# Order of work in a fused attention and expert kernel: Tanh after the first query copies, a token turn before values, an output projection before a feature turn, one output transfer a slot later

### What does this kernel compute?

```python
x = x + tanh(g_xattn[0]) * xattn(layernorm(x), ctx_768, Wq, Wk, Wv, Wo, bo)
x = x + tanh(g_ffn[0]) * ffn(layernorm(x), ln_gamma, ln_beta, router_w, gate_up_w, down_w)

# xattn: 16 heads of 64, 154 context keys of width 192
q, k, v = x @ Wq, context @ Wk, context @ Wv
out = softmax(q k^T * 64**-0.5) v
return out @ Wo + bo

# ffn: 8 experts, the best 2 for each token, hidden width 512
xf = layernorm(x) * gamma + beta
p = softmax(xf @ router_w.T);  dense_gate = top-2 of p
for e in experts:
    xe = xf * dense_gate[:, e];  gate, up = split(xe @ gate_up_w[e].T)
    out += (silu(gate) * up) @ down_w[e].T
return x + out
```

### Which lines change?

Five edits. (1) 50 warming matmuls in place of 58. (2) ScalarE takes its wait for the small inputs and the two Tanh to behind the four first query copies. (3) The second group's tokens are turned on TensorE behind the second slot's scores and ahead of the last two of `values`, and the copies of that turn (`high_part`, `low_part` of part 0) are taken out of slot 0 and put ahead of it. (4) Where the features are turned in an odd slot (iterations 1 and 2, slot 9), the output projection of that slot comes ahead of the turn. (5) The sync engine sends the last attention output at step 11, not 10.

```diff
-            WARMING = 58
+            WARMING = 50
...
-                    if j == NA - 1:
+                    if j == NA:
                         send_output(NI - 1)
...
                         attend(i, u - 1)
+                    turning = not first and u == turn_unit(i) and u % 2 == 1
+                    if turning:
+                        project_half(i, u, (u % UPT) // 2)
                     if not first:
                         route_step(i, u)
...
-                    if u % 2 == 1 and not (first and u < UPT):
+                    if u % 2 == 1 and not turning and not (first and u < UPT):
                         project_half(i, u, (u % UPT) // 2)
...
                 for u in range(2):
                     for _ in scores(0, u):
                         pass
+                    if u == 1:
+                        group_job(1, 1, 0, JOB_BANK, lambda: pe.wait_ge(s["proj_sb"][4], 1))
                     values(1, (2 * u, 2 * u + 1))
-                group_job(1, 1, 0, JOB_BANK, lambda: pe.wait_ge(s["proj_sb"][4], 1))
...
-                    if w in JOB_READ and not (last and u >= 8):
+                    if w in JOB_READ and not (first and u == 0) and not (last and u >= 8):
                         high_part(g, JOB_READ[w], JOB_BANK, (u // 8 + 1) % 2)
...
+                for k in range(1, 5):
+                    high_part(0, k, FIRST_BANK, 0)
                 act.wait_ge(s["small_in"], 96)
                 nc.scalar.activation(tgx[:, :], gx[:, :], ACT.Tanh)
                 nc.scalar.activation(tgf[:, :], gf[:, :], ACT.Tanh).then_inc(s["tanh"], 1)
-                for k in range(1, 5):
-                    high_part(0, k, FIRST_BANK, 0)
                 for u in range(2):
                     for _ in exps(0, u):
                         pass
+                high_part(1, 0, JOB_BANK, 1)
...
-                    if w in JOB_READ and not (last and u >= 8):
+                    if w in JOB_READ and not (first and u == 0) and not (last and u >= 8):
                         low_part(g, JOB_READ[w], JOB_BANK, (u // 8 + 1) % 2)
...
                     if u == 0:
                         normalise(0, 1)
+                    else:
+                        low_part(1, 0, JOB_BANK, 1)
                     for m in (2 * u, 2 * u + 1):
                         value(1, m)
```

### What does the profiler show before the change?

One profiled execution on the slowest core, in us unless ns is written; L12 is line 12 of the kernel. 1 busy time (PEld: TensorE's weight loads), 2 busy tenths in 40 slices (PEclk: granted clock), 3 DMA queues, 4 the chain that ended last, 5 costly groups with the idle time before them and its releaser, 6 DMA issues.

```text
span 540.4 us, 12012 instructions
## 1 busy us (share of the span) xinstructions
PE 507.4 (94%) x3736; PEld 472.4 (87%) x3736; DVE 339.0 (63%) x810; ACT 290.6 (54%) x881; POOL 216.7 (40%) x243
## 2 busy tenths in 40 slices
PE   9999999999999999999998789989889999999992
PEld 7798999999999999999998677777768888888881
DVE  6856676677768778587686777588745553333330
ACT  4437666656555666455656565676336654444341
POOL 6361100306504469318374177326423423332332
PEclk9999999999999999999999999999999999999998
DMA  8800000599991011000023076564396733333421
GB/s 202 271 3 1 1 1 2 177 297 285 293 295 46 0 39 49 29 0 10 31 80 97 0 206 203 131 137 107 87 236 168 147 60 52 50 59 60 60 26 24
DMA packets 50835, 54.37 MB, mean 101 GB/s; under 512 B 8864, under 2 KB 47264, under 8 KB 50784
## 3 DMA queue, kind: packets, MB, share of 16 engines
q1 hardware_dynamic: 43632, 44.38, 28.7%
q0 software_dynamic: 7152, 9.33, 11.3%
HBM read 24.12 MB, written 29.58 MB: 99 GB/s over the span
## 4 chain that ended last, share of the span: by engine, by line
PE 65%; DVE 9%; DMA 6%; issue 5%; SPq 5%; ACT 3%; POOL 3%; DVEq 2%; POOLq 2%; ACTq 0%
PE bank L919 13%; PE bank L742 9%; PE bank L704 8%; PE bank L688 8%; PE bank L939 7%; PE bank L766 7%; PE bank L718 4%; PE bank L929 2%; PE bank L751 2%; DMA rw<-in_router_wT_dram 2%; DMA out_dram<-yq,tok 1%; DVE nmax L1217 1%; PE bank L862 1%; DMA expert_queue<-rows,row_at 1%; PE bank L785 1%
## 5 line engine op out<-in xcount | busy, mean ns | idle before, releaser
L1027 ACT ACTIVATE probs<-bank,nmax 128x154 f32<-128x154 f32 x256 | 98.5, 396 | 80.3 <-DVE nmax L1217 80.3
L605 POOL DMA_INDIRECT out_dram<-yq,tok x39 | 61.8, 1584 | 118.6 <-ACT yq L1105 70.5
L742 PE MATMUL bank<-vdiag,pT 128*128 128x128 f32 (+2 forms) x640 | 78.9, 270 | 1.4 <-DVE pT L1388 0.7
L742 PEld LDWEIGHTS bank<-vdiag,pT 128*128 128x128 f32 (+1 forms) x640 | 76.5, 192 | 2.2 <-DVE oT_lo L1241 1.2
L1217 DVE TENSOR_REDUCE nmax<-bank 128x2 f32<-128x308 f32 x128 | 57.0, 476 | 33.0 <-PE bank L704 32.8
L919 PE MATMUL bank<-gu_hi,xqT_hi 128*128 (+1 forms) x156 | 67.9, 435 | 0.0
L919 PE MATMUL bank<-gu_lo,xqT_hi 128*128 (+1 forms) x156 | 61.4, 394 | 0.0
L919 PE MATMUL bank<-gu_hi,xqT_lo 128*128 (+1 forms) x156 | 61.2, 393 | 0.0
L1584 DVE TENSOR_TENSOR hidT_lo<-bank,hidT_hi 128x512 fp32r<-128x512 f32 x39 | 26.9, 690 | 46.9 <-ACT hidT_hi L1098 46.6
L1579 DVE TENSOR_TENSOR hid<-hid,bank 128x512 f32<-128x512 f32 x39 | 26.8, 687 | 43.9 <-PE bank L919 43.3
L1027 ACT ACTIVATION_READ_ACCUMULATOR probs<-bank,nmax 128x1 f32 x256 | 53.1, 208 | 0.0
(11 more groups left out here) (213 smaller groups left out, 1347.6 us busy)
## 6 DMA issues: line engine op xcount, KB each, us to landing
expert_queue<-zrow SPq DMA_DIRECT2D x8, 2184.5 KB, 23.4
gu_raw<-in_gate_up_wT_dram SPq DMA_DIRECT2D x16, 512.0 KB, 4.3
xq<-expert_queue SPq DMA_DIRECT2D x39, 128.0 KB, 2.9
dn_raw<-in_down_wT_dram SPq DMA_DIRECT2D x8, 512.0 KB, 4.4
x<-in_x_dram SPq DMA_DIRECT2D x4, 512.0 KB, 13.3
out_dram<-out SPq DMA_DIRECT2D x8, 256.0 KB, 4.4
wq_raw<-in_L_xattn_Wq_dram SPq DMA_DIRECT2D x1, 1024.0 KB, 12.0
wo_raw<-in_L_xattn_Wo_dram SPq DMA_DIRECT2D x1, 1024.0 KB, 10.7
```

Source lines behind the costliest of these rows:

```text
L605: nc.gpsimd.indirect_dma_start(out[:, :], bass.IndirectOffsetOnAxis(tok[j % (2 * RT)][:, 0:1], 0), yq[p][:, :], None, compute_op=ALU.add). ...
L742: last = nc.tensor.matmul(at[:, col0 + j0 * DH:col0 + j0 * DH + n], pT[u % 2][0:rows, b, :], v, start=(b == 0), stop=(b == NBLK - 1), skip ...
L1027: last = nc.scalar.activation(probs[u % 4][:, j * NKB:(j + 1) * NKB], S_BANK[hf][:, m * NKB:(m + 1) * NKB], ACT.Exp, bias=nmax[:, u % 4, j ...
```

### How fast was the old version?

| | before |
|---|---|
| median of 3 runs | 545.36 us (545.05 to 545.48) |
| the profiled execution | 542.52 us, span 540.4 us |
| mean granted TensorE clock | 0.995 |
| PE busy | 507.4 us, 94% of the span |
| DVE busy | 339.0 us, 63% |
| ACT busy | 290.6 us, 54% |
| POOL busy | 216.7 us, 40% |
| chain that ended last | PE 65%, DVE 9%, DMA 6%, issue 5%, SPq 5%, ACT 3% |

### What happened to the run time?

The kernel now needs 0.84% less time.

The changed kernel takes 541.20 us (median of 7 runs, 538.95 to 542.73) against 545.48 us before (7 runs, 544.56 to 547.31). The ratio is 0.9916, with a 95% interval of 0.9893 to 0.9938: 4.6 us less, between 3.4 and 5.8. The profiled execution took 541.2 us.

A forecast was written before the change was run, and what follows sets the result against it. TensorE, busy 94% of the span, was taken to set the pace; 1.5 + 0.4 + 0.6 + 1.2 + 1.6 = 5.3 us, taken as 5.1, gave 540.3 us, within 538.6 to 543.0 us.

The forecast's parts named there:

- The output transfer: Late in the kernel: sent ahead of a row load, it leaves TensorE idle 1.7 us; row load first gains 1.6 us.
- The projection ahead of the feature turn: Slot 9: the turn waits twice for VectorE's pT, 1.7 us in all; the projection fills the hole, counted 1.2 us.
- the deduction of half a microsecond for a turn that ends nearer to the next slot: Slot 9: the next slot's transposes wait for the feature copies, so 1.2 us was counted of the 1.7 us wait.
- Tanh behind the query copies: At the start: TensorE idles 1.54 us for the low query part behind ScalarE's small-inputs wait; 1.5 us taken off.
- Fewer warming matmuls: At the start: keys and values run ahead, projections still need the query weights' low half; at most 0.5 us, counted 0.4.
- The token turn ahead of the last values: Before the first slots: 0.61 us of xT_lo leaves the chain over VectorE, last values are delayed; 0.6 us net.
- The way to a slower kernel that was feared: After 50 warming matmuls key weights missing, TensorE idles, clock lowered through keys and values: some 7 us, about 547.5; slower 0.03.

### Why was the prediction right, and which terms of its sum were off?

The forecast was 540.3 us, 5.1 us less than before; measured were 541.2 us, 4.3 us less by the medians and 4.6 by the ratio. The main cause was as forecast in kind: TensorE sets the pace, and waits of its own went away. It lay mostly in the two later edits. With only the projection ahead of the feature turn and the output sent a step later, the kernel took 541.48 us against 545.73, ratio 0.9924 (0.9897 to 0.9952), against 0.9916 (0.9893 to 0.9938) for the whole change. The three edits at the start, without these two, measured 0.9972 (0.9947 to 0.9997), 1.5 us less.

The output transfer, forecast at 1.6 us: right, and a little small. In the kernel before, the sync engine issued the output ahead of a row load that TensorE needed next, and TensorE recorded 1.7 us of idle time for it. The forecast blamed the order, and the 4.86 us that the load took to land; what it didn't name is that the sync engine first stood 4.8 us waiting for VectorE to finish the output. With the output a step later the row load was issued at 388.1 us and not at 393.2. Behind that load the changed kernel gained 2.1 us on the old one, and so did the kernel with this edit alone and that with both later edits (2.11 and 2.09). Set against all five traces with the old order it is 1.6 to 2.5 us. In the profile of before the wait cost 0.4 us more than its recorded idle time; part of it is that the products ahead of the wait took 1.65 us to their end, against 1.47 where the next work followed at once.

The projection ahead of the feature turn, forecast at 1.2 us: right, and under-sized. TensorE had waited 0.84 us for a VectorE copy in each of two turns. Each turn gave 0.83 us back, 1.69 to 1.73 us over both in three kernels with the edit. The step that failed was the deduction of half a microsecond for a turn that ends nearer to the next slot: the next slot's transposes followed with 0.2 us of issue time on the weight loads and no loss in the slots behind.

Tanh behind the query copies, forecast at 1.5 us: the wait was read rightly, but taken as if every execution had it. With the old order it was 1.5, 1.4 and 1.1 us in three traces and nothing in two, in which the first projection began at 25.2 to 25.3 us and not at 22.5 to 24.0, so that the small inputs had landed by the time they were wanted. In both of these x was late and the granted clock had fallen, to 0.78 to 0.88 in the five microseconds on either side of 20 us. Alone the edit measured 0.8 us less (ratio 0.9986, 0.9954 to 1.0017).

Fewer warming matmuls, forecast at 0.4 us: this step failed as argued. The forecast had the start bounded by VectorE's low half of the query weights at a fixed time. The traces have it bounded by the load of x: the first projection began 11.4 us behind the first statistics of x in all five traces in which TensorE's granted clock stayed at 1.00 until then, with 58 matmuls as with 50, although x came between 11.0 and 12.6 us. With 50 matmuls the keys came earlier and then stood behind those statistics: TensorE waited 2.2 us for them in the changed kernel, and the first projection began at 24.0 us against 22.45 in the old profile. At most some 0.5 us were there to be won in that old profile, the only one of eight in which VectorE did not wait for x.

The token turn ahead of the last values, forecast at 0.6 us: 0.5 us in each of three traces, where a wait of 0.7 us for the low token part gave way to one of 0.3; too little to be seen in a time (alone 0.9997, 0.9973 to 1.0021).

By the traces the terms that are always there come to 2.1 + 1.65 + 0.5 = 4.25 us, and Tanh adds between 0 and 1.5. That range holds the measured 4.6 us. So the total came out as near as it did partly by luck: the two later edits were put 0.95 us too low, and the warm-up and Tanh together 0.4 to 1.9 us too high.

The way to a slower kernel that was feared, a clock that falls because the warm-up is shorter, did not show: in both profiles with 50 matmuls the granted clock was 1.00 up to 300 us. The 7 us that it was to cost come from no row; where the clock did fall at the start, in three profiles with 58 matmuls, the first projection was 1.7 us later for it.

Why the two profiled spans differ by only 1.3 us, then: the profiled execution of the old kernel had met none of three disturbances that nearly all of the other seven traces have, those of the changed kernel and of six kernels with a part of the edits. Its first statistics of x began at 11.0 us, against 11.5 to 12.6 in the seven. Its clock did not dip around 300 us, as it did in the seven; in the changed kernel that dip cost 1.7 us (against the old kernel's trace the same instruction starts 1.64 us sooner at 305 us and 0.07 us later at 326). It did not cost that everywhere: from 294 to 396 us the kernels with only the output, only the projection or only Tanh moved lost 0.2 us or less, with a shorter dip (granted clock 0.98 and 0.68 from 300 to 310 us with only the output moved, against 0.61 and 0.70 from 305 to 315 us in the changed kernel), and the other four lost 1.7 to 2.2 us. Whether the edits have a part in that stays open. And VectorE was not held up by GpSimd at 276 us, as it was in six of the seven, at 1.4 us, of which 0.6 stayed lost. The old kernel's clock dips too: its mean granted clock was 0.981 to 0.996 over 31 timed runs, with a median of 0.988, against 0.995 in the profiled execution. The seven runs of the changed kernel have a median of 0.989, so the clock does not account for the measured gain. Of the old kernel's loads and of that meeting with GpSimd the timed runs tell nothing; that they are the same in both kernels is argued from the five traces of kernels with one or two edits.

### What carries over to other kernels?

Where one engine is busy almost everywhere, read its waits one by one, and fill each with work that is ready: a transfer that nobody waits for goes behind the one that somebody does, and a matmul with its inputs at hand goes ahead of one that waits for a copy. Here such waits came off at their recorded length or a little more (0.83 us for 0.84, 2.1 for 1.7), and stayed off to the end. A transfer whose data isn't ready holds up everything behind it on the engine that issues it: look at what that engine waits for as well. But before a wait at the start of a kernel is put in a sum, ask whether it hangs on two loads racing, and look at more than one execution of the kernel before.

### What did the runs show of the hardware?

**A near tie between VectorE and GpSimd.** In the last iteration a tiny VectorE instruction, 128x8 elements, starts within 0.03 us of a GpSimd product over 128x512. Timeline of before, then of after:

```profile
276.17 1.32 POOL L515 TENSOR_TENSOR xf<-xf,gamma_b 128x512 f32<-128x512 f32 x1
276.18 0.16 DVE L1472 SCALAR_TENSOR_TENSOR lead_at<-base_cnt,expert_no 128x8 f32<-128x8 f32 x1
```

```profile
273.92 1.29 POOL L515 TENSOR_TENSOR xf<-xf,gamma_b 128x512 f32<-128x512 f32 x1
273.94 1.30 DVE L1479 SCALAR_TENSOR_TENSOR lead_at<-base_cnt,expert_no 128x8 f32<-128x8 f32 x1
```

The same instruction takes 0.16 us in one and 1.30 us in the other, until GpSimd is done, and the slots behind it lose 1.37 us, of which 0.8 come back. The kernel with only the output moved has it too (1.30 us), the one with the three start edits does not (0.16 us). The Trainium skill, "SBUF — State Buffer", section "Who interferes with whom", says that a VectorE instruction with two inputs in SBUF contends with a GpSimd instruction that reads SBUF, and that the order of issue decides who is blocked. The traces agree that the two contend: both instructions read two tiles there, and VectorE took 1.30 us in six traces and 0.16 us in two. Which of them came first the traces don't show, since GpSimd's recorded start is ahead by 0.01 to 0.03 us in all eight; its product took 1.32 us in the two in which VectorE got through and 1.29 to 1.30 us in the six.

**The clock.** TensorE's granted clock fell for some microseconds after stretches with idle time, but not each time. Windows of the kernel with projection and output moved (span, busy time of PE, PEld, DVE, ACT and POOL with counts, granted clock, DMA share, GB/s), and of the kernel after:

```profile
15.00:20.00 5.00, 3.69 (x14) 3.18 (x15) 4.71 (x11) 1.69 (x3) 0.92 (x1) 0.78 1.06 360
20.00:25.00 5.00, 5.00 (x22) 4.25 (x22) 3.71 (x5) 1.05 (x2) 1.44 (x1) 0.88 0.85 267
```

```profile
300.00:305.00 5.00, 3.63 (x37) 3.31 (x36) 4.30 (x14) 2.95 (x12) 0.06 (x1) 1.00 0.00 0
305.00:310.00 5.00, 3.83 (x19) 3.48 (x18) 3.67 (x14) 4.17 (x15) 2.42 (x6) 0.61 0.01 3
310.00:315.00 5.00, 5.00 (x34) 5.00 (x34) 2.18 (x9) 2.88 (x8) 3.78 (x5) 0.70 0.40 97
```

A figure between 0.5 and 1 is a stretch partly at 1.2 and partly at 2.4 GHz. The old kernel's profile was as idle in the same slots (3.43 of 5 us busy from 300 to 305 us, 3.04 in the next five) and kept 1.00. At the start, three of the six profiles with 58 warming matmuls dipped after a wait of 1.9 to 2.0 us for the keys' low part, and the changed kernel, with 50, did not after 2.2 us. Whether the number of warming matmuls has a part in this stays open; eight traces can't tell.

**The first loads.** From one execution to the next, the first statistics of x began between 11.0 and 12.6 us and ScalarE got the query weights between 16.8 and 18.8 us, over the eight traces. As the first projection follows the statistics of x at a fixed distance, that alone is a spread of 1.6 us at the start, as large as most of the terms of this study.
